# Five order lists and the PSUM bank numbers of a hand-sequenced linear-attention and local-attention kernel

**Trace summary.** How to read it: one execution, slowest core, us unless ns; L and a number is a source line. 1 busy time by engine, 2 the same in 40 slices (tenths; PEclk the granted TensorE clock), 3 DMA queues, 4 the chain that set the end, 5 groups by cost and what they waited for, 6 DMA issues and landing times.

```text
span 246.3 us, 6963 instructions; the slowest of 8 cores (244.4 to 246.4 us)
## 1 busy us (share of the span) xinstructions
PE 210.8 (86%) x2454; PEld 154.3 (63%) x2454; DVE 188.3 (76%) x480; ACT 178.4 (72%) x426; POOL 146.9 (60%) x245
## 2 busy tenths in 40 slices
PE   0879689868899999997799999899998988989680
PEld 0345537334579686566685868677895856978570
DVE  1589899999678878998676998576895688766552
ACT  2257644698787798767989857999759499996630
POOL 6456871779967526899570799740561918832322
PEclk9979999999999999999999999999999999999995
DMA  6689200101010100102001112000210000200001
GB/s 122 170 190 303 76 0 3 25 20 24 3 46 23 24 3 22 36 11 68 1 4 43 45 25 65 4 3 1 47 24 0 22 3 3 68 3 21 24 0 43
DMA packets 5553, 9.95 MB, mean 40 GB/s; under 512 B 912, under 2 KB 2192, under 8 KB 5520
## 3 DMA queue, kind: packets, MB, share of 16 engines
q1 hardware_dynamic: 5088, 8.89, 14.2%
q10 hardware_dynamic: 432, 0.62, 1.2%
HBM read 5.26 MB, written 0.52 MB: 23 GB/s over the span
## 4 chain that ended last, share of the span: by engine, by line
PE 52%; DVE 15%; ACT 15%; POOL 8%; issue 7%; DMA 1%; POOLq 0%; ACTq 0%; DVEq 0%
PE psum L736 7%; PE psum L676 7%; ACT probs L928 5%; PE psum L791 5%; PE psum L755 4%; PE psum L719 4%; PE psum L804 4%; PE psum L688 3%; PE psum L707 3%; PE psum L625 3%; PE psum L747 2%; POOL qk_rows L1384 2%; POOL qk_rows L1388 2%; DVE s_low L1181 2%; PE psum L621 1%
## 5 line engine op out<-in xcount | busy, mean ns | idle before, releaser
L1384 POOL TENSOR_TENSOR qk_rows<-qk_rows,qk_tmp 128x512 f32<-128x512 f32 x32 | 40.8, 1274 | 1.4 <-DVE qk_tmp L1170 1.4
L928 ACT ACTIVATE probs<-psum,s_low 128x128 f32<-128x128 f32 x128 | 34.9, 391 | 2.7 <-DVE s_low L1181 2.7
L676 PE MATMUL psum<-wqkv_sb,h_cols 128*128 128x512 f16 x144 | 34.4, 380 | 1.9 <-ACT h_rows L952 0.8
L1388 POOL TENSOR_TENSOR qk_rows<-qk_rows,qk_rnorm 128x512 f32<-128x512 f32 x32 | 33.6, 1050 | 2.5
L676 PEld LDWEIGHTS psum<-wqkv_sb,h_cols 128*128 128x128 f16 x144 | 12.8, 98 | 18.0 <-issue 3.4
L883 ACT ACTIVATE qk_sq<-psum 128x512 f32<-128x512 f32 x32 | 18.3, 610 | 6.8 <-PE psum L676 6.8
L1152 DVE TENSOR_REDUCE qk_sum<-qk_sq 128x16 f32<-128x1024 f32 x16 | 19.4, 1214 | 4.1 <-ACT qk_sq L883 4.1
L1369 POOL TENSOR_TENSOR qk_step<-qk_guess 128x16 f32<-128x16 f32 x16 | 3.5, 216 | 31.6 <-ACT qk_guess L893 31.6
L1167 DVE TENSOR_TENSOR qk_rows<-psum,rope 128x512 f32<-128x512 f32 x32 | 21.9, 684 | 0.0
L1170 DVE TENSOR_TENSOR qk_tmp<-psum,rope 128x512 f32<-128x512 f32 x32 | 21.8, 682 | 0.0
L1181 DVE TENSOR_REDUCE s_low<-psum 128x8 f32<-128x1024 f32 x16 | 19.5, 1217 | 1.7 <-PE psum L707 1.3
(11 more groups left out here) (171 smaller groups left out, 538.2 us busy)
## 6 DMA issues: line engine op xcount, KB each, us to landing
v_even<-v_rows SPq DMA_DIRECT2D x28, 130.0 KB, 2.3
qk_rows<-in_wqkv SPq DMA_DIRECT2D x1, 768.0 KB, 5.4
k_cols<-in_wqkv SPq DMA_DIRECT2D x1, 768.0 KB, 11.8
x_in<-in_x SPq DMA_DIRECT2D x4, 128.0 KB, 5.5
probs<-in_constants SPq DMA_DIRECT2D x1, 512.0 KB, 10.0
wo_sb<-in_wo SPq DMA_DIRECT2D x1, 512.0 KB, 9.8
out<-x_in SPq DMA_DIRECT2D x4, 128.0 KB, 1.7
w_sb<-in_w SPq DMA_DIRECT2D x1, 384.0 KB, 12.8
```

The lines of the kernel that those rows point to most:

```text
L676: mm = pe.matmul(to[:, :], h_cols[st.l][:, x_half, st.j * P:(st.j + 1) * P], wqkv_sb[:, st.l, w_half, w * INNER:(w + 1) * INNER], start=(n ...
L928: act.activation(probs[st.l][:, n, :], bank[b[half]][:, c * P:(c + 1) * P], ACT.Exp, bias=s_low[st.l][:, a, n:n + 1]).then_inc(act_p.of(st ...
L1384: pool.tensor_tensor(rows(w), rows(w), qk_tmp[l][:, w, :], ALU.add).then_inc(pool_qk.of(st), 1)
L1388: pool.tensor_tensor(heads64(rows(w)), heads64(rows(w)), qk_rnorm[l][:, a, w * HEADS:(w + 1) * HEADS].unsqueeze(2).to_broadcast([P, HEADS, ...
```

**Timings so far.**

| what | us |
|---|---|
| time, median of 3 runs | 247.95 (247.89 to 248.66) |
| the profiled execution's own time | 248.35 |
| its span on the slowest core | 246.4 |
| spans of the other cores | 244.4 to 246.3 |
| TensorE (matmul) busy | 210.8 |
| VectorE busy | 188.3 |
| ScalarE busy | 178.4 |
| GpSimd busy | 146.9 |

**Computes.**

```python
# x: (16, 512, 128) f32
x = x + layernorm(linear_attention(layernorm(x)))   # 16 heads of 8, causal, phi = elu + 1, rotary
x = x + layernorm(ffn_stack(layernorm(x)))          # two layers of:
#   h = shift_token(x); q, k, v = split(h @ wqkv)           8 heads of 64
#   q, k = l2norm(q) * qs, l2norm(k) * ks, rotated by tables
#   x = x + softmax over the own and the previous 64 keys (q k^T) v @ wo
#   h = layernorm(shift_token(x)); a, g = split(h @ w1 + b1)
#   x = x + (a * gelu(g)) @ w2 + b2
```

**Change tried.** All five lists of `ORDER` are replaced by others with the same steps; no step is added, dropped or altered, and no other line of the program changes. In the TensorE list nearly all bank numbers differ too. The diff, cut to the places that are spoken of below:

```diff
 "tensor":
...
-        as:020@5413 at:030 aqkv:021@0 as:030@1236 ao:020@5 cu:001@3 h:000@7 ao:030@2 awo:010@5 cu:011@6 qkv:000@174
-        at:001 aqkv:031@5 at:011 qkv:010@724 as:001@3501 qkt:000@50 ao:001@3 h:010@5 s:000@12 qkv:020@407 qkt:010@65
+        as:020@7256 at:030 aqkv:021@1 as:030@4530 ao:020@7 cu:001@3 ao:030@4 h:000@2 awo:010@5 cu:011@6 qkv:000@147
+        at:001 qkv:010@720 aqkv:031@0 at:011 as:001@3145 qkt:000@43 ao:001@0 h:010@1 s:000@23 qkv:020@407 qkt:010@25
...
-        o:121@56 w2:110@1 ot:121@5 pt:131@26 o:131@34 wo:121@1 ot:131@7 h2t:101@2 wo:131@3 sh:111@6 w1:101@74
-        w1:111@03 w1:121@60 h2t:111@6 w2:101@5 w1:131@74 w1:141@65 w1:151@37 w2:111@0
+        o:121@34 w2:110@2 ot:121@0 pt:131@64 o:131@12 h2t:101@4 wo:121@0 ot:131@5 wo:131@4 sh:111@5 w1:101@23
+        w1:111@02 w1:121@42 h2t:111@6 w2:101@3 w1:131@16 w1:141@27 w1:151@15 w2:111@5
 "vector":
...
-        mask:010 phi:030 arope:001 qslot:020 ln_attn:000 den:030 norm_attn:000 arope:011 ln_mid:000 qslot:030 mask:020
-        phi:001 norm_mid:000 mask:030 phi:011 den:001 arope:021 h:000 ln_attn:010 den:011 norm_attn:010 ss:000
+        mask:010 arope:001 phi:030 qslot:020 ln_attn:000 den:030 norm_attn:000 arope:011 phi:001 qslot:030 mask:020
+        ln_mid:000 phi:011 mask:030 norm_mid:000 den:001 arope:021 h:000 ln_attn:010 den:011 norm_attn:010 ss:000
...
 "gpsimd":
...
-        tables:000 slots:020 ar:030 aq:020 lower:000 r_attn:000 aq:030 add_mid:000 ar:001 ar:011 slots:030 r_mid:000
-        masks:000 aq:001 r_attn:010 slots:001 add_mid:010 aq:011 slots:011 norms:000 normalize:000 r_mid:010 norms:010
-        normalize:010 slots:021 tables:100 ar:021 norms:020 normalize:020 ar:031 norms:030 normalize:030 r_attn:001
-        aq:021 add_mid:001 shx:000 r_ffn:000 r_mid:001 slots:031 aq:031 lower:100 norms:001 normalize:001 norms:100
+        tables:000 ar:030 aq:020 lower:000 r_attn:000 ar:001 aq:030 slots:020 ar:011 slots:030 add_mid:000 r_mid:000
+        slots:001 masks:000 tables:100 aq:001 slots:011 r_attn:010 aq:011 ar:021 add_mid:010 norms:000 normalize:000
+        r_mid:010 norms:010 normalize:010 ar:031 norms:020 normalize:020 norms:030 normalize:030 r_attn:001 aq:021
+        shx:000 slots:021 add_mid:001 slots:031 r_ffn:000 r_mid:001 aq:031 lower:100 norms:001 normalize:001 norms:100
...
```

More of the change, by code:

```diff
@@ L126 @@
     "tensor": """
-        yt:000@6 aqkv:000@5 yt:010@1 aqkv:010@0 aqkv:020@5 cu:000@3 yt:001@2 aqkv:030@2 at:000 cu:010@6 as:000@4750
-        at:010 cu:020@3 ao:000@0 aqkv:001@7 as:010@2416 at:020 ao:010@5 yt:011@4 awo:000@2 cu:030@6 aqkv:011@7
-        as:020@5413 at:030 aqkv:021@0 as:030@1236 ao:020@5 cu:001@3 h:000@7 ao:030@2 awo:010@5 cu:011@6 qkv:000@174
-        at:001 aqkv:031@5 at:011 qkv:010@724 as:001@3501 qkt:000@50 ao:001@3 h:010@5 s:000@12 qkv:020@407 qkt:010@65
-        as:011@3126 s:010@45 pt:000@06 o:000@01 qkv:030@623 pt:010@01 ao:011@4 ot:000@7 o:010@01 qkt:020@25 wo:000@6
@@ L132 @@
[L132 to L141, removed]
@@ L142 @@
-        h2t:011@2 o:101@34 sh:110@0 w1:031@21 w1:041@65 w1:051@47 w1:100@12 w2:011@5 w1:110@34 h:111@6 w1:120@72
-        qkt:111@01 qkv:121@657 s:111@01 h2t:110@3 qkv:131@342 pt:111@16 ot:101@5 o:111@01 wo:101@5 w1:130@70
-        qkt:121@65 w1:140@14 ot:111@7 s:121@56 wo:111@0 w2:100@4 w1:150@07 qkt:131@13 sh:101@5 pt:121@16 s:131@23
-        o:121@56 w2:110@1 ot:121@5 pt:131@26 o:131@34 wo:121@1 ot:131@7 h2t:101@2 wo:131@3 sh:111@6 w1:101@74
-        w1:111@03 w1:121@60 h2t:111@6 w2:101@5 w1:131@74 w1:141@65 w1:151@37 w2:111@0
+        yt:000@1 aqkv:000@4 yt:010@1 aqkv:010@2 aqkv:020@1 cu:000@0 yt:001@4 aqkv:030@4 at:000 cu:010@5 as:000@1602
@@ new lines @@
+        cu:020@3 at:010 ao:000@6 as:010@1724 at:020 aqkv:001@0 aqkv:011@1 yt:011@2 ao:010@5 awo:000@4 cu:030@0
+        as:020@7256 at:030 aqkv:021@1 as:030@4530 ao:020@7 cu:001@3 ao:030@4 h:000@2 awo:010@5 cu:011@6 qkv:000@147
+        at:001 qkv:010@720 aqkv:031@0 at:011 as:001@3145 qkt:000@43 ao:001@0 h:010@1 s:000@23 qkv:020@407 qkt:010@25
+        as:011@1362 s:010@45 pt:000@16 o:000@01 qkv:030@460 pt:010@13 ot:000@5 ao:011@7 qkt:020@23 o:010@56 s:020@12
+        awo:001@7 wo:000@4 ot:010@6 cu:021@5 wo:010@0 qkt:030@46 sh:000@0 at:021 pt:020@47 s:030@01 as:021@4327
@@ new lines @@
+        o:020@56 cu:031@4 h2t:000@3 h:001@2 pt:030@07 ot:020@5 w1:000@13 o:030@67 w1:010@05 at:031 w1:020@26
+        qkv:001@173 w2:000@2 h:100@3 as:031@6054 wo:020@7 qkv:100@321 ao:021@0 ot:030@7 qkv:011@512 wo:030@6
+        qkv:110@207 ao:031@1 qkt:100@43 sh:010@4 s:100@01 qkt:001@43 s:001@67 pt:100@31 h2t:010@0 awo:011@5 o:100@34
+        qkt:011@62 w1:030@07 w1:040@14 w1:050@52 pt:001@36 s:011@01 o:001@45 w2:010@3 qkt:110@27 h:110@3 ot:001@4
+        ot:100@6 h:011@0 s:110@12 qkv:120@356 wo:100@0 qkv:021@174 pt:011@52 pt:110@65 o:011@23 wo:001@6 qkv:130@745
@@ new lines @@
+        o:110@01 ot:011@6 qkt:120@32 wo:011@6 qkv:031@234 s:120@01 qkt:021@74 ot:110@6 s:021@45 sh:001@0 qkt:130@31
+        pt:120@62 wo:110@0 s:130@23 h2t:001@7 sh:100@1 pt:021@65 w1:001@64 w1:011@07 w1:021@51 qkt:031@60 w2:001@4
+        s:031@56 h:101@7 o:120@01 o:021@23 qkv:101@743 pt:130@65 ot:021@0 ot:120@1 pt:031@62 wo:021@0 o:031@34
+        o:130@12 qkv:111@763 ot:031@5 wo:120@0 qkt:101@24 wo:031@5 s:101@12 ot:130@7 sh:011@6 wo:130@5 h2t:100@7
+        pt:101@02 sh:110@1 h2t:011@7 o:101@34 w1:031@25 w1:041@70 w1:051@12 w1:100@73 w2:011@6 w1:110@07 h:111@2
@@ L147 @@
+        w1:120@65 qkt:111@40 qkv:121@637 s:111@01 h2t:110@4 qkv:131@243 pt:111@16 ot:101@5 o:111@01 wo:101@6 w1:130@50
+        qkt:121@16 ot:111@7 w1:140@41 s:121@56 wo:111@4 w2:100@7 qkt:131@14 sh:101@0 pt:121@51 s:131@67 w1:150@30
+        o:121@34 w2:110@2 ot:121@0 pt:131@64 o:131@12 h2t:101@4 wo:121@0 ot:131@5 wo:131@4 sh:111@5 w1:101@23
+        w1:111@02 w1:121@42 h2t:111@6 w2:101@3 w1:131@16 w1:141@27 w1:151@15 w2:111@5
     """,
@@ L149 @@
         ln_in:000 norm_in:000 ln_in:010 norm_in:010 ln_in:001 arope:000 phi:000 norm_in:001 arope:010 den:000
-        ln_in:011 phi:010 arope:020 qslot:000 den:010 phi:020 arope:030 mask:000 qslot:010 norm_in:011 den:020
-        mask:010 phi:030 arope:001 qslot:020 ln_attn:000 den:030 norm_attn:000 arope:011 ln_mid:000 qslot:030 mask:020
-        phi:001 norm_mid:000 mask:030 phi:011 den:001 arope:021 h:000 ln_attn:010 den:011 norm_attn:010 ss:000
-        rope:000 arope:031 qslot:001 ss:010 ln_mid:010 mask:001 norm_mid:010 rope:010 h:010 max:000 qslot:011 ss:020
@@ L154 @@
-        rope:020 mask:011 max:010 o:000 ss:030 rope:030 o:010 wo:000 phi:021 max:020 ln_attn:001 den:021 wo:010
-        norm_attn:001 phi:031 sh:000 qslot:021 ln_mid:001 ln_ffn:000 max:030 mask:021 norm_ffn:000 norm_mid:001 o:020
-        h2t:000 den:031 h:001 o:030 gate:000 gate:010 gate:020 qslot:031 ss:001 w2:000 rope:001 h:100 wo:020 mask:031
-        ss:100 rope:100 wo:030 ss:011 rope:011 rope:110 sh:010 max:100 ln_ffn:010 ss:110 norm_ffn:010 max:001
-        ln_attn:011 o:100 h2t:010 norm_attn:011 gate:030 gate:040 gate:050 ln_mid:011 max:011 w2:010 norm_mid:011
@@ L159 @@
[L159 to L167, removed]
+        ln_in:011 phi:010 arope:020 qslot:000 den:010 phi:020 mask:000 arope:030 qslot:010 den:020 norm_in:011
@@ new lines @@
+        mask:010 arope:001 phi:030 qslot:020 ln_attn:000 den:030 norm_attn:000 arope:011 phi:001 qslot:030 mask:020
+        ln_mid:000 phi:011 mask:030 norm_mid:000 den:001 arope:021 h:000 ln_attn:010 den:011 norm_attn:010 ss:000
+        rope:000 qslot:001 arope:031 ln_mid:010 ss:010 mask:001 norm_mid:010 rope:010 h:010 max:000 qslot:011 ss:020
+        rope:020 mask:011 max:010 o:000 phi:021 ss:030 rope:030 o:010 max:020 wo:000 ln_attn:001 phi:031 den:021
+        wo:010 norm_attn:001 sh:000 ln_ffn:000 qslot:021 ln_mid:001 max:030 mask:021 norm_ffn:000 norm_mid:001 o:020
@@ new lines @@
+        h2t:000 den:031 h:001 o:030 gate:000 gate:010 gate:020 qslot:031 ss:001 w2:000 rope:001 h:100 wo:020 mask:031
+        ss:100 rope:100 ss:011 rope:011 wo:030 rope:110 sh:010 ln_ffn:010 max:100 ss:110 norm_ffn:010 max:001
+        ln_attn:011 o:100 h2t:010 norm_attn:011 ln_mid:011 gate:030 gate:040 gate:050 max:011 o:001 w2:010
+        norm_mid:011 h:110 h:011 max:110 ss:120 rope:120 wo:100 ss:021 rope:021 o:011 wo:001 ss:130 rope:130 o:110
+        wo:011 ss:031 max:120 rope:031 sh:001 ln_ffn:001 max:021 norm_ffn:001 wo:110 h2t:001 max:130 sh:100 gate:001
@@ new lines @@
+        gate:011 gate:021 ln_ffn:100 w2:001 max:031 h:101 o:021 o:120 ss:101 rope:101 o:031 wo:021 o:130 ss:111
+        rope:111 wo:120 wo:031 max:101 sh:011 norm_ffn:100 ln_ffn:011 wo:130 norm_ffn:011 h2t:100 h2t:011 o:101 sh:110
+        gate:031 gate:041 gate:051 gate:100 w2:011 ln_ffn:110 h:111 norm_ffn:110 gate:110 gate:120 ss:121 max:111
+        rope:121 h2t:110 ss:131 o:111 wo:101 rope:131 gate:130 max:121 wo:111 gate:140 w2:100 sh:101 ln_ffn:101
+        ln_out:000 max:131 norm_ffn:101 gate:150 o:121 w2:110 norm_out:000 o:131 wo:121 ln_out:010 h2t:101 wo:131
```

(41 more changed lines are left out.)

**Effect.** New time over old: 1.0118, so slower.

The changed kernel takes 251.28 us (median of 250.36, 250.62, 251.94 and 274.65) against 247.92 us before: a ratio of 1.0118, 95% interval 1.0083 to 1.0154. It is slower; the forecast was 246.6 us, in a range up to 249.8 us. (In the run of 274.65 us four of the eight cores had a mean clock of 0.81 to 0.87; the ratio leaves it out, and the median of the other three is 250.62 us.) The profiled execution took 250.62 us, with a span of 248.6 us on its slowest core; the busy times are those of before within 1.1 us, so the work is the same and the loss is waiting or a lower clock.

A forecast was written before the change was run, and what follows sets the result against it. Work being the same on every engine, only idle time on the path could change. GpSimd's 2.36 us less, against 1 us charged for add_mid:000, gave about 1.3 us net: 246.6 us, range 243.6 to 249.8.

The forecast's parts named there:

- Later stages give nothing.: Later stages and the tail from the last wo to the store: nearly the same order, so no gain was given.
- GpSimd has 2.36 us less to do ahead of the norms of the third tile (layer 0, tile 2), and this is a gain.: GpSimd before tile 020's norms: moving the second layer's rotary table into earlier idle holes was to save 2.36 us.
- The late residual addition on GpSimd (`add_mid:000`) costs 1 us of the 2.: First layer's start: add_mid:000 behind four other GpSimd steps, at most some 2 us of delay, half charged, 1 us.
- Slower if that delay goes through in full and new banks make TensorE wait at a few more matmuls, near 249.5 us.: Slower case: full add_mid:000 delay plus TensorE waits from new bank reuse, near 249.5 us; slower by over 0.3% given 0.26.

**Why the prediction was wrong.**

The main cause of the measured loss is the new place of one GpSimd step. The product that makes the second layer's rotary table, 2.36 us long on GpSimd, now runs beside a small VectorE operation, the maximum of the linear attention's denominators and a constant, which takes 2.06 us instead of 0.18 in all eight cores, and the first tile of the layers starts 1.1 us later. With that step alone put back, the ratio to before fell from 1.0118 to 1.0036: 0.82 of 1.18 points, and the two intervals don't touch. Moved alone, in the old lists, it costs 0.65%, and there it holds two other VectorE operations (2.75 us instead of 0.69); cut in four shorter products at the new place, it lets the maximum go after 0.44 us.

The page of the Trainium skill "SBUF — State Buffer", section "Who interferes with whom", offers the reason: GpSimd and VectorE share a pair of SBUF ports, and an instruction such as `tensor_scalar`, where it runs in a two-port mode, is blocked for the whole of a GpSimd instruction that started first, while on this chip a `tensor_reduce` never is. The trace agrees on both: 2.06 us for the maximum, which is a `tensor_scalar`, and 0.29 us, as before, for the reduction that began at 39.07 us beside the same product. No run shows the ports or the mode themselves.

Step by step:

- *Later stages give nothing.* Right. From the first scores of the layers to the end a core at full clock needs 190.3 to 190.7 us before and 190.2 to 190.5 after: counted from the last sums of the first sequence's linear attention, the scores start at 26.0 us before and at 27.1 to 27.2 after, and the end is at 216.3 to 216.7 and at 217.4 to 217.6.
- *GpSimd has 2.36 us less to do ahead of the norms of the third tile (layer 0, tile 2), and this is a gain.* This is the step that failed. The idle time of 3.26 us was read as a free place, and only GpSimd's own queue was looked at. The neighbour that ran in that hole, VectorE, lost 1.9 us there. Nor was there anything to win: GpSimd came free for these norms at 62.08 us after, and then sat 3.87 us waiting for ScalarE; even with the table put back it waits 1.28 us there. From 54 to 66 us the chain of waits of the slowest core has no step of GpSimd in it, before or after. And with the table step alone moved in the old lists the time from the first scores to the end was 190.3 to 190.6 us, against 190.3 to 190.7 before: the term put at 2.36 us is worth nothing.
- *The late residual addition on GpSimd (`add_mid:000`) costs 1 us of the 2.* The delay came (33.45 to 35.12 us, with the transposes of the first layer's input some 0.8 us later after the linear attention's last sums), but with the table put back, in the cores whose clock stayed up, the transposes of q and k start 23.7 us after those sums against 23.5 before: by this count it costs 0.1 to 0.2 us. Putting `add_mid:000` forward again made the kernel slower, 1.0229, as VectorE then waited 1.70 us for a step that had come behind it; this doesn't price the delay alone.
- *Slower if that delay goes through in full and new banks make TensorE wait at a few more matmuls, near 249.5 us.* That it came out slower is not this branch's merit: the main cost, the held VectorE operation, is not in it, and the delay did not go through in full. The waits for banks did come, and one of them cost more than its own length. In the new lists TensorE waits 1.95 us for a bank ahead of the transposes of q and k (1.43 before), and in five cores the granted clock was about half from 54 to 58 us, in four of them only behind that wait; 32 matmuls took 1.94 us instead of 1.08, and these cores end 1.3 to 2.4 us after the others. In the old lists, where no core's clock fell there, another order of four banks made that wait 2.25 us and brought the lower clock to five cores: 0.91% slower, where the cores that kept their clock lost 0.7 to 1.0 us and the others 1.2 to 1.7 us more. So this is a second cost, apart from the first; the moved table step alone left the clock at 1.00 in all cores.

What stays open: with the table step put back in the new lists and the transposes of k given a free bank, which took the wait of 1.95 us away, the kernel is still at 1.0034 (1.0014 to 1.0054), no better than with the table step alone (1.0036). Two things are left. A part of the loss seems to lie ahead of the sums from which all this is counted: over all runs the shortest span of any core is 244.2 us before, 244.8 with the table step put back and 245.0 with the free bank too, while from those sums on the shortest is 216.3 us in all three. No run tells which move costs it. And low clocks still come, earlier, in three cores. Other waits stand ahead of them: in every core TensorE waits some 1.27 us for ScalarE to read v out of a bank (before, it waited 0.23 us at this step, for VectorE), and 1.22 us a little later (1.17 before). Putting one qkv step back in the stretch made the two 0.89 and 2.10 us and did not end the low clocks. Whether one of these waits brings them, and why some cores keep their clock and others don't in the same program, was not settled. The parts don't add up exactly either: 1.1 us of the held maximum is about 0.45% of the time, and the step that holds it is worth 0.82; the rest fits the count of cores with a lower clock (five, against three with the step back), which one execution each can't prove.

**What to carry to other kernels.**

An idle hole on GpSimd is not free where a VectorE instruction beside it is held, as here, where 0.18 us became 2.06: before a long GpSimd product is moved, list what VectorE runs in those microseconds, and try the product in pieces if it must stand there (0.44 us here). When the banks of PSUM are dealt out, ask which engine releases each one and what stands ahead of that release; here a wait of TensorE of 2.25 us instead of 1.43 cost the 0.8 us by which it was longer, and in five of eight cores 1.2 to 1.7 us more behind it, at the lower clock. On several cores read each core's clock in the stretch, since the slowest one is the time.

**What the runs showed of the hardware.**

A VectorE maximum of 128x16 elements and a constant took 0.18 us alone and 2.06 us beside a GpSimd product over 128x1024 elements that had begun before it, ending 0.03 us after it; with four products of 128x256 elements, some 0.72 us each, it took 0.44 us, so there VectorE got in between two GpSimd instructions that follow each other. The granted clock of TensorE fell to its lower level in some of the eight cores, and not in others, around the end of the same wait of 2.25 us in the same program: counted from the same sums, the cores at the lower level ended 1.2 to 1.7 us later. A lower clock a few microseconds earlier, from 46 to 54 us, cost three cores next to nothing (216.4 to 216.7 us, against 216.3 and 216.5 in the two that kept it).
